# Gathering the first 14 columns of x before the sortedness flag is read

**Profile.** One profiled execution on the slowest core, in us unless ns is written; L12 is line 12 of the kernel. 1 busy time (PEld: TensorE's weight loads), 2 busy tenths in 40 slices (PEclk: granted clock), 3 DMA queues, 4 the chain that ended last, 5 costly groups with the idle time before them and its releaser, 6 DMA issues.

```text
span 1311.5 us, 10132 instructions
## 1 busy us (share of the span) xinstructions
PE 529.9 (40%) x2732; PEld 449.0 (34%) x2732; DVE 823.9 (63%) x1686; ACT 342.3 (26%) x1247; POOL 986.0 (75%) x997
## 2 busy tenths in 40 slices
PE   0299999999911110001444434444322124130000
PEld 0178888888810000001444423444322124120000
DVE  6679999999878884007888889985523624330000
ACT  1545455555123331001222222222211212200000
POOL 6777767777777777777777777777777777777767
PEclk9999999999965555555555555555555555555555
DMA  5999998110000000025555545541101011010000
GB/s 154 208 238 240 241 245 216 27 41 11 12 11 12 11 12 25 11 89 171 171 182 196 178 157 196 189 142 54 51 19 55 19 52 52 17 42 11 12 10 12
DMA packets 149505, 124.27 MB, mean 95 GB/s; under 512 B 119847, under 2 KB 130789, under 8 KB 143236
## 3 DMA queue, kind: packets, MB, share of 16 engines
q1 hardware_dynamic: 115828, 88.01, 22.5%
q0 software_dynamic: 31600, 21.93, 7.9%
q10 hardware_dynamic: 2016, 13.65, 2.6%
HBM read 65.40 MB, written 62.08 MB: 97 GB/s over the span
## 4 chain that ended last, share of the span: by engine, by line
POOL 44%; issue 15%; DMA 0%; POOLq 0%
POOL arena L661 28%; POOL out_dram L669 14%; POOL halves L641 1%; DMA halves<-carry,idx_carry 0%; POOLq L151 0%; POOL end_state L690 0%; POOL out_dram L694 0%; POOL end_row L677 0%; POOLq L666 0%; POOLq L673 0%
## 5 line engine op out<-in xcount | busy, mean ns | idle before, releaser
L628 POOL DMA_INDIRECT rows<-in_x_dram,idx_src x196 | 209.4, 1069 | 71.2 <-issue 63.3
L641 POOL DMA_INDIRECT halves<-rows,idx_dst x196 | 203.2, 1037 | 61.1 <-issue 61.1
L669 POOL DMA_INDIRECT out_dram<-rows,idx_out x196 | 191.1, 975 | 62.4 <-issue 62.4
L661 POOL DMA_INDIRECT arena<-halves,idx_src x196 | 185.8, 948 | 64.5 <-issue 62.8
L661 POOL DMA_INDIRECT arena<-halves,idx_dst_s x196 | 185.4, 946 | 59.8 <-issue 59.8
L905 PE MATMUL psM<-w2p,arena 65*128 65x384 f32 x392 | 170.1, 521 | 41.0 <-ACT arena L746 23.4
L1413 DVE TENSOR_REDUCE arena<-arena 128x896 f32<-128x1792 f32 x14 | 28.4, 2032 | 192.2 <-DMA arena<-halves,idx_dst_s 192.2
L916 PEld LDWEIGHTS psR<-prods,ident 128*128 128x128 f32 x896 | 125.1, 197 | 38.4 <-issue 2.7
L916 PE MATMUL psR<-prods,ident 128*128 128x112 f32 x896 | 123.8, 278 | 0.5 <-DVE prods L1239 0.5
L996 PE MATMUL psR<-ident,hd 128*128 128x128 f32 x112 | 30.9, 432 | 227.5 <-DVE hd L1468 227.5
L1233 DVE TENSOR_TENSOR prods<-psM,arena 128x384 f32<-128x384 f32 x196 | 106.9, 545 | 0.0
(11 more groups left out here) (224 smaller groups left out, 1350.1 us busy)
## 6 DMA issues: line engine op xcount, KB each, us to landing
halves<-paired SPq DMA_DIRECT2D x24, 1024.0 KB, 6.8
paired<-halves SPq DMA_DIRECT2D x24, 1024.0 KB, 7.6
states<-hd ACTq DMA_DIRECT2D x14, 952.0 KB, 4.0
paired<-in_x_dram SPq DMA_DIRECT2D x24, 512.0 KB
out_dram<-prods SPq DMA_DIRECT2D x24, 512.0 KB, 3.1
arena<-dist_row SPq DMA_DIRECT2D x14, 448.0 KB, 4.9
rows<-in_x_dram,idx_src POOLq DMA_INDIRECT x196
halves<-in_x_dram SPq DMA_DIRECT2D x1, 3136.0 KB, 12.5
```

The lines of the kernel that those rows point to most:

```text
L628: pool.indirect_dma_start(x_src[:, c], None, x, bass.IndirectOffsetOnAxis(ap=idx_src[:, c:c + 1], axis=0)).then_inc(x_in[n % 2], DMA)
L641: pool.indirect_dma_start(halves1, bass.IndirectOffsetOnAxis(ap=idx_dst[:, c:c + 1], axis=0), rows[:, c], None, bounds_check=half_bound, o ...
L661: pool.indirect_dma_start(lring[:, b, k * GROUP + t], None, nodes1, bass.IndirectOffsetOnAxis(ap=idx[:, c:c + 1], axis=0)).then_inc(l_in[b ...
L669: pool.indirect_dma_start(out, bass.IndirectOffsetOnAxis(ap=idx_out[:, c:c + 1], axis=0), rows[:, c], None, bounds_check=bound, oob_is_err ...
```

**Starting point.**

| What | Value |
|---|---|
| median of 3 runs | 1311.05 us (1309.86 to 1313.59) |
| the profiled execution: its own time, its span | 1313.35 us, 1311.5 us |
| busy share of the span: POOL, DVE, PE, ACT | 75%, 63%, 40%, 26% |
| chain that ended last, by engine | POOL 44%, issue 15% |
| 196 gathers of x (L628), busy and idle before | 209.4 us, 71.2 us |
| 196 scatters to halves1 (L641), first and last start | 288.5 us, 551.5 us |
| stores of the halves1 fill (L535), first and last start | 40.3 us, 222.1 us |
| 392 gathers of the second layer (L661), busy and idle before | 371.2 us, 124.3 us |
| 196 stores of output rows (L669), busy and idle before | 191.1 us, 62.4 us |

**Task.**

```python
edge_index = jnp.stack([src, dst])
h = jnp.maximum(_layernorm(x, axis=-1), 0.0)
x = x + _L0_gnn_ref(h, edge_weight, edge_attr_3, edge_index, w1, b1, w2, b2)   # Fj = h[src]; out.at[dst].add(msg)
h = jnp.maximum(_layernorm(x, axis=-1), 0.0)
x = x + _L1_gnn_ref(h, edge_index, w, fc_w, fc_b, bias)                        # softmax over each src, sum per src
```

**Change tried.** VectorE computes `idx_src` right after `src` is cast to float, and GpSimd gathers the first chunk of 14 columns with it before it waits for the flag. In the branch that sorts, the index is computed anew and the 14 columns are gathered once more. The later code waits on `idx_src_ready` as before, which VectorE now raises without work behind the branch. Two memsets move from GpSimd to VectorE: the row of ones in `hidden`, ahead of the wait for the edge lists, and the zeros in `paired`, between the flag and the branch. TensorE waits for the first of them on a semaphore of its own.

```diff
--- before.py
+++ after.py
@@ -367,6 +367,8 @@
         prep, acts = sem("prep"), sem("acts")
         vsq_done, vnorm, vstd, idx_src_ready = map(sem, ("vsq_done", "vnorm", "vstd", "idx_src_ready"))
         w2_ready, lweights = sem("w2_ready"), sem("lweights")
+        guessed, r_guess, r_again = sem("guessed"), sem("r_guess"), sem("r_again")
+        bias_row = sem("bias_row")
         dist_turned, dist_copied, dist_stored = map(sem, ("dist_turned", "dist_copied", "dist_stored"))
         pool_turn = sem("pool_turn")
         x_in = [sem("x_in0"), sem("x_in1")]
@@ -586,12 +588,16 @@
             pool.memset(vec[:], 1.0).then_inc(prefilled, 1)
             pool.memset(eps[:], EPS).then_inc(prefilled, 1)
             pool.wait_ge(prefilled, 6)
-            pool.memset(hidden[HIDDEN:HIDDEN + 1], 1.0).then_inc(prefilled, 1)
-            pool.wait_ge(prefilled, 7)
             bound = pool.to_reg(NODES - 1)
             half_bound = pool.to_reg(2 * NODES - 1)
-            pool.memset(paired[:, :, :, 1], 0.0).then_inc(zeroed, 1)
-
+
+            def gather_x(c, landed):
+                pool.indirect_dma_start(x_src[:, c], None, x, bass.IndirectOffsetOnAxis(ap=idx_src[:, c:c + 1], axis=0)
+                                        ).then_inc(landed, DMA)
+
+            pool.wait_ge(guessed, 1)
+            for c in range(GROUP):
+                gather_x(c, x_in[0])
 
             pool.wait_ge(flagged, 1)
             with pool.If(pool.value_load(flag[:], min_val=0, max_val=1) > 0):
@@ -618,16 +624,16 @@
                     gather_records(2 * i + 1, 1, i)
                 for b in range(2):
                     pool.wait_ge(r_in[b], GATHERED * CHUNKS // 2)
-
-
-            pool.wait_ge(idx_src_ready, 1)
-            for n in range(CHUNKS):
+                pool.wait_ge(r_guess, 1)
+                for c in range(GROUP):
+                    gather_x(c, r_again)
+
+
+            for n in range(1, CHUNKS):
                 if n >= 2:
                     pool.wait_ge(x_in[n % 2], GATHERED * (n // 2))
                 for c in range(n * GROUP, (n + 1) * GROUP):
-                    pool.indirect_dma_start(x_src[:, c], None, x,
-                                            bass.IndirectOffsetOnAxis(ap=idx_src[:, c:c + 1], axis=0)
-                                            ).then_inc(x_in[n % 2], DMA)
+                    gather_x(c, x_in[n % 2])
 
 
             for b in range(2):
@@ -712,6 +718,7 @@
             with act.If(act.value_load(flag[:], min_val=0, max_val=1) > 0):
                 for k in range(len(SORT_COPIES)):
                     copy_payload(k, r_sorting, r_pay_copied)
+                act.wait_ge(r_again, GATHERED)
 
 
             act.wait_ge(idx_src_ready, 1)
@@ -890,7 +897,7 @@
             turn.then_inc(dist_turned, 1)
             pe.wait_ge(dist_copied, 1)
             pe.wait_ge(w2_ready, 1)
-            pe.wait_ge(prefilled, 7)
+            pe.wait_ge(bias_row, 1)
 
             LAG = 2
             STEPS24 = [24 * t // HALF for t in range(HALF + 1)]
@@ -1042,8 +1049,11 @@
 
             st.do(dve.memset(ones32[:], 1.0))
             st.do(dve.memset(chain[:, 0:1], 0.0))
+            dve.memset(hidden[HIDDEN:HIDDEN + 1], 1.0).then_inc(bias_row, 1)
             dve.wait_ge(ids_in, 7 * DMA)
             dve.tensor_copy(src_f[:], src_i[:]).then_inc(floats, 1)
+            dve.wait_ge(floats, 1)
+            TS(idx_src[:], src_f[:], float(NODES - 1), None, ALU.min).then_inc(guessed, 1)
             dve.tensor_copy(dst_ext[:], dst_ext_i[:]).then_inc(floats, 1)
             dve.tensor_copy(dst_f[:], dst_ext_i[:, 1:COLS + 1]).then_inc(floats, 1)
             dve.wait_ge(floats, 3)
@@ -1052,6 +1062,7 @@
             dve.wait_ge(flag_turned, 1)
             st.link(dve.tensor_reduce(unsorted_1[:], psT[0:1, 0:P], AX.X, ALU.max))
             dve.tensor_copy(flag[:], unsorted_1[:]).then_inc(flagged, 1)
+            dve.memset(paired[:, :, :, 1], 0.0).then_inc(zeroed, 1)
 
             def halves(a, distance):
                 v = a.rearrange("p (m two d) -> p m two d", two=2, d=distance)
@@ -1123,7 +1134,10 @@
                 dve.tensor_copy(vec[:], record[:, :, 2:5])
                 dve.tensor_copy(src_f[:], record[:, :, 0]).then_inc(r_unpacked, 1)
                 dve.wait_ge(r_unpacked, CHUNKS + 1)
-            TS(idx_src[:], src_f[:], float(NODES - 1), None, ALU.min).then_inc(idx_src_ready, 1)
+                dve.wait_ge(x_in[0], GATHERED)
+                TS(idx_src[:], src_f[:], float(NODES - 1), None, ALU.min).then_inc(r_guess, 1)
+                dve.wait_ge(r_again, GATHERED)
+            dve.sem_inc(idx_src_ready, 1)
 
             so = Steps(dve, sorting)
             so.do(dve.tensor_copy(skey[:, 0, 0:COLS], src_f[:]))
```

**Predicted.** The prediction took GpSimd's queue to bound the kernel from its first gather to the end. A first gather 9.0 us earlier, less 3.0 us for GpSimd's branch, gave 6.0 us less: 1305.0 us, range 1302.0 to 1309.5.

**Outcome.** New time over old: 0.9937, so faster.

The changed kernel took 1303.75 us in the median of 4 runs (1302.37 to 1305.38), the kernel before 1312.27 us in 4 runs beside it. The ratio is 0.9937 with a 95% interval of 0.9925 to 0.9949: 8.3 us less.

What follows compares the result with a forecast made beforehand.

Steps and rivals of the forecast that it cites:

- GpSimd's queue bounds the kernel from its first gather to the end: GpSimd's gathers and scatters: bringing the first gather forward brings the end forward equally, until another engine is overtaken.
- The index can follow the cast of src at once, for a first gather at about 6.4 us: Kernel start: with the index right after the cast, the first gather moves from 15.43 to about 6.4 us, 9.0 earlier.
- The branch gives 3.0 us of it back: GpSimd's flag load and branch, formerly hidden in the wait, now stand between gathers 14 and 15 and cost 3 us.
- Two engines might hinder each other over the moved memsets, and cost 2.8 us: VectorE's moved 3.08 us memset delays GpSimd's first memsets and src loads about 2.8 us; with 5.4 us branch, 1310.2 us.
- Nobody else is overtaken: Scatter start: the halves1 fill, issued by 222.1 us, leaves enough slack before the scatter at 288.5 us.

**Why the prediction held.**

The prediction was 1305.0 us, in a range of 1302.0 to 1309.5, against 1312.27 us for the kernel before; measured were 1303.75 us, 8.3 us less by the ratio (0.9937, 0.9925 to 0.9949). **The main cause: GpSimd's queue of indirect DMAs sets the end, and its first gather moved from 15.43 us to 6.14 us, because it no longer waits for the flag and for an engine's flag load and branch behind it.** With the index just as early but the gathers kept behind GpSimd's branch, the gain was only 2.1 us (0.9984, 0.9974 to 0.9993).

The forecast gain was 6.0 us, so the gain was 2.3 us more; the time lies closer than that, 1.25 us off, because the forecast started from 1311.05 us, the median of the kernel before in three runs, and a fourth raised that median to 1312.27.

Point by point:

- **GpSimd's queue bounds the kernel from its first gather to the end: right.** From first gather to end of span, the profiled executions took 1296.1 us before and 1294.5 after. With only the memsets moved (first gather at 12.44 us) it was 1296.0, with the index early but the gathers behind the branch (12.34 us) 1295.4, with the memsets back on GpSimd (7.75 us) 1295.4, and with two columns gathered ahead (6.07 us) 1293.5. The start varied by 9.4 us and that length by 2.5. Behind the first gather nearly all of GpSimd's idle time is the gap of about 0.3 us before each issue; the one longer wait for another's result was 1.7 to 1.8 us, for rows carried over to the second layer, in every one of these profiles.
- **The index can follow the cast of src at once, for a first gather at about 6.4 us: right.** It came at 6.14 us, 9.29 us earlier where 9.0 were expected.
- **The branch gives 3.0 us of it back: mis-sized, and this is the term that made the forecast gain, 6.0 us, too small.** Without it the sum is 9.0 us, against 8.3 measured. In the changed kernel gather 15 stands 0.30 us behind gather 14, so the branch took nothing back. It is not free: with the index early and no gather ahead of the branch, 4.4 us passed between the flag (7.95 us) and the first gather (12.34 us). With two gathers ahead, 1.2 us stuck out before the third (1.49 us of idle time instead of 0.30); with 14, nothing. So it passed while gathers ahead of it executed, and the trace has the rows for it: in the changed kernel GpSimd's sequencer loaded the flag at 9.30 us and was through the branch instruction by 10.15 us, when ten of the 14 gathers had not yet started. Adding a cost to the path because it stands between two instructions of one engine was the wrong step; what counts is the queued work that covers it, here 14 gathers of 1.25 us each against 4.4 us.
- **Two engines might hinder each other over the moved memsets, and cost 2.8 us: did not happen, and the reverse did.** VectorE's 3.04 us memset ran from 1.74 to 4.78 us, and GpSimd's memset of vec beside it took 0.60 us at 1.71 us, exactly as before. It was the GpSimd memset that had held up VectorE's cast of dst (1.94 us); with it gone the cast took 0.25 us and the flag came 1.48 us earlier. With the memsets back on GpSimd the same wait fell on the index, which took 1.82 us instead of 0.26. The Trainium skill (SBUF — State Buffer, "Who interferes with whom") says that a VectorE instruction with at most one SBUF input, outside the modes that use two ports, doesn't contend with GpSimd. The memsets here agree with that. The Trainium skill (SBUF — State Buffer, "SBUF: two separate sides") says that of a VectorE instruction in such a mode and one of GpSimd the one that starts first keeps the shared ports for its whole length, and the other waits. The 1.94 us cast started 0.06 us after the GpSimd memset and ended 0.11 us after it, which looks like that; which mode the cast ran in, no row tells.
- **Nobody else is overtaken: right.** The last store of the halves1 fill was issued at 221.2 us and the scatter began at 274.6 us with no wait beyond the usual 0.3 us per issue.

What each part brought, by the runs: the memsets alone 2.4 us (ratio 0.9982), since the flag came 1.8 us earlier and the index 4.2 us after it instead of 5.4; the early index with the gathers behind the branch no more than that (0.9984); the gathers ahead of the flag the remaining 6.2 us (0.9937 against 0.9984). With the gathers ahead and the memsets left on GpSimd the kernel took 1302.8 us (0.9928, 0.9912 to 0.9945), so the memset move adds nothing that these runs resolve.

Where the 1.6 us went with the memsets left on GpSimd is not shown. The time less the start of the first gather (medians of the times, starts of the profiles) is 1297.0 us for the kernel before and 1297.4, 1297.6 and 1297.6 us with the memsets alone, with the gathers behind the branch and in the changed kernel, but 1295.0 us there. The two profiles do contain the 1.6 us: their spans are 1300.6 us in the changed kernel and 1303.1 us with the memsets on GpSimd. But the first is the fastest of four runs, the second the slowest of four, and another 1.6 us of the difference is one wait that varies.

That wait stands before one gather in the middle, always number 114, which waits for "issue" far longer than the usual 0.30 us. It differed from profile to profile: 4.20 us before, 3.27 with the memsets alone, 3.91 with the gathers behind the branch, 2.54 with two columns ahead, and these two. First GpSimd's timeline of the changed kernel, then that of the kernel with the memsets back on GpSimd:

```profile
159.11 0.95 POOL L595 DMA_INDIRECT rows<-in_x_dram,idx_src  x1 [3.57 <-issue]
```

```profile
162.60 0.95 POOL L598 DMA_INDIRECT rows<-in_x_dram,idx_src  x1 [5.19 <-issue]
```

Single gathers of up to 2.3 us, where 0.95 is usual, vary as well. Both are of the size by which runs of one kernel differ, 2.4 to 5.1 us; that they cause it is not shown, as one run of each kernel was profiled. Of the 10.9 us between the profiled spans, 0.6 are this wait and some 1 us the net of such long issues (gathers 4.0 us less busy, scatters 2.8 us more). The wait can be put down to variation. The other need not be: in the three profiles with gathers ahead of the flag, gathers and scatters together were busy for 410.3 to 411.4 us, against 412.6 before and 413.5 with the memsets alone, so 1 to 3 us may belong to the earlier gathers, which one profile of each kernel cannot decide.

Still open: why the next gather came 3.5 us after GpSimd's branch instruction with no gather ahead of it (4.4 us from the flag), and 1.1 us after it with two ahead (2.0 us from the flag).

**What to carry to other kernels.**

Where one engine's queue is busy from its first instruction to the end, look at what that first instruction waits for: work that doesn't need a decision can be issued ahead of it, and redone in the rare case. A load of a flag and a branch then hide behind the work queued ahead, so look for enough of it: two gathers left 1.2 us uncovered, 14 left none. When a wait is taken off such a queue, ask which wait stands right behind it: the index made early gained nothing by itself, since behind GpSimd's own branch the first gather started at 12.34 us, where it had started at 12.44 us behind VectorE's (both with the memsets moved).

**What the runs showed of the hardware.**

- A flag load and a skipped branch took 4.4 us on GpSimd (flag at 7.95 us, first gather at 12.34), 5.4 us on VectorE in the kernel before, and at most 1.3 us on ScalarE (8.00 to 9.30 us in the changed kernel). The branch instruction itself ended 0.9 us after the flag on GpSimd (8.83 us), and 3.5 of the 4.4 us followed it. VectorE's memset of 1.76 us between flag and branch did not lengthen it: from flag to the first instruction behind the branch 4.1 us passed with the memset, and 5.2 us with the memsets back on GpSimd. VectorE, too, ran on to its branch: it loaded the flag at 8.12 us and branched at 9.02 us while that memset ran from 8.38 to 10.14 us. The Trainium skill (Runtime: NRT & Kernel Launch, "Instruction fetch mechanics") says that instructions come in blocks fetched by DMA, ahead of a sequential stream, and that a branch taken to a place outside the fetched blocks has to wait for a fetch. That would fit the 3.5 us, and three packets of the instruction queue did move in them (9.89 to 10.57 us), but for which engine, the trace doesn't say, and with two gathers ahead the next gather started at 9.95 us, before the packets of that time had landed.
- GpSimd's sequencer passed the branch with ten or more indirect DMAs still to start: 11 at the flag load (9.30 us) and ten at the end of the branch (10.15 us).
- GpSimd's queue stalled after a fixed number of its indirect DMAs, for 2.5 to 5.2 us before gather 114 and for 1.6 to 1.7 us 196 issues later, in every kernel here. The number stayed 114 with 14 gathers issued ahead of the branch and with none. A fetch of instructions is not what the changed kernel's trace shows there: the wait ran from 155.54 to 159.11 us, and no packet of an instruction queue moved between 141.3 and 161.7 us. The cause stays open.
